# Token normalisation, transposes and expert ranking moved into the attention stage; routing without softmax, one-hots on VectorE

## The diff under test

Mean and variance of batches 0 to 2 are taken as soon as their attention output is added. GpSimd, instead of ScalarE and VectorE, computes their reciprocal square root (a guess from the bits and three Newton steps, 14 small dependent operations) and normalises the tokens. Their transposes, and the logits and ranking of tiles 0 to 3, stand within the attention steps; batch 2's transposes stand ahead of the last attention product. The last output projection and `shared_gate_up` are cut in parts, with logits in between. Experts are chosen from the logits, without a softmax; the pair's weights come later from one exponential of the difference. Slots are split into tile and row by rounding in floating point instead of integer steps; the one-hots are made from half-precision tables, and the product `id_tile` moves from GpSimd to VectorE.

```diff
@@ GpSimd
-            for t in range(NT):
-                pool.wait_ge(S["xhat2_ready"], t + 1)
-                pool.dma_start(xhat_rows[128 * t:128 * t + 128, :], xhat2[:, t, :])...
-            nc.gpsimd.tensor_tensor(id_tile, is_tile, pair_id..., ALU.mult)...
+            for b in range(B - 1):
+                tiles = slice(2 * b, 2 * b + 2)
+                root = rstd[:, tiles]
+                pool.wait_ge(S["mv2"], 2 * b + 2)
+                refine(nc.gpsimd.tensor_scalar(spread, meanvar[:, tiles, 1], EPS, None, ALU.add))
+                refine(nc.gpsimd.tensor_scalar(root.bitcast(I32), spread.bitcast(I32), -0.5, GUESS, ALU.mult, ALU.add))
+                for _ in range(REFINE):
+                    refine(nc.gpsimd.tensor_tensor(square, root, root, ALU.mult))
+                    refine(nc.gpsimd.tensor_tensor(square, square, spread, ALU.mult))
+                    refine(nc.gpsimd.tensor_scalar(square, square, -0.5, 1.5, ALU.mult, ALU.add))
+                    refine(nc.gpsimd.tensor_tensor(root, root, square, ALU.mult))
+                for t in range(2 * b, 2 * b + 2):
+                    nc.gpsimd.tensor_scalar(xhat2[:, t, :], tok[:, t, :], meanvar[:, t, 0:1], rstd[:, t:t + 1],
+                                            ALU.subtract, ALU.mult).then_inc(S["xhat2_ready"], 1)
...
@@ ScalarE, attention steps and after
+                if u == 0 and b >= 2:
+                    tokens_for_experts(b - 2)
-            deviations(NORM_PARTS[0], "mv2", "std2")
-            for b in range(B - 1):
-                tokens_for_experts(b)
-            deviations(NORM_PARTS[1], "mv2", "std2")
-            act.activation(warm, eps_col, ACT.Exp)
-            tokens_for_experts(B - 1)
-            act.activation(prob, logit, ACT.Exp)...
+            tokens_for_experts(2)
+            act.activation(warm, eps_col, ACT.Sqrt)
+            deviations(LAST, "mv2", "std2")
+            act.activation(warm_silu, eps_col, ACT.Silu)
+            shared_silu(0)
+            tokens_for_experts(3)
+            shared_silu(1)
+            act.wait_ge(S["gap_ready"], 1)
+            act.activation(small[:, 1, :], small[:, 0, :], ACT.Exp)...
+            shared_silu(2)
@@ VectorE
+                if u == 3 and b:
+                    statistics(range(2 * b - 2, 2 * b), "stats2", "mv2", ...)
+                    if b == B - 1:
+                        top_two(0)
             normalise(3 * B - 1)
-            normal(NORM_PARTS[0], xhat2, 0, "std2", "rstd2", "xhat2_ready")
             add_attention(B - 1)
+            statistics(LAST, "stats2", "mv2", ...)
+            normal(LAST, xhat2, 0, "std2", "rstd2", "xhat2_last")
+            top_two(1)
...
+            shared_hidden(0)
+            top_two(2)
...
+            shared_hidden(1)
...
+            step(vec.tensor_tensor(is_tile, first_slot_h..., base_h..., ALU.is_equal))
+            vec.tensor_tensor(id_tile, is_tile, pair_id_h..., ALU.mult).then_inc(S["id_tile_ready"], 1)
+            vec.tensor_tensor(is_part, iota_h..., part_h..., ALU.is_equal).then_inc(S["is_part_ready"], 1)
@@ TensorE, attention steps and after
+                if u == 0 and b >= 2:
+                    tokens_for_experts(b - 2)
+                if u == 2 and b == B - 1:
+                    gate_logits(0)
...
+            tokens_for_experts(2)
             attend(3 * B - 1)
-            for b in range(2):
-                tokens_for_experts(b)
-            project_out(B - 1)
-            tokens_for_experts(2)
-            shared_gate_up(0)
-            gate_logits(NORM_PARTS[0])
-            tokens_for_experts(B - 1)
-            gate_logits(NORM_PARTS[1])
-            shared_gate_up(1)
-            rank_and_count()
-            base()
-            shared_gate_up(2)
-            slot_tokens()
-            shared_gate_up(FC)
+            project_out(B - 1, range(0, 2))
+            gate_logits(1)
+            project_out(B - 1, range(2, 3))
+            shared_gate_up(0)
+            tokens_for_experts(3)
+            shared_gate_up(1, range(0, 1))
+            gate_logits(2)
+            shared_gate_up(1, range(1, 2))
+            rank_and_count()
+            base()
+            shared_gate_up(2)
+            shared_gate_up(FC, range(0, 1))
+            slot_tokens()
+            tile_experts()
+            shared_gate_up(FC, range(1, 2))
             shared_down(0)
```

More of the change, by code:

```diff
@@ L58 @@
 EPS = 1e-5
+ROUND = 1.5 * 2 ** 23
+GUESS = float(0x5f3759df)
+REFINE = 3
 HALVES = (range(0, NT // 2), range(NT // 2, NT))
-NORM_PARTS = (range(0, NT - 2), range(NT - 2, NT))
+LOGIT_PARTS = (range(0, 4), range(4, 6), range(6, NT))
+LAST = range(NT - 2, NT)
 QK = QUADS * 128
@@ L63 @@
 FILL_SET = 2
-MEMBER_STEP = 5 + 2 * NT + 3
 def constants():
@@ L206, in program @@
         bproj = carve(C)
[L209 to L214, removed]
+        x2T = carve(B * 2 * N, x_base).rearrange("p (b k n) -> p b k n", b=B, k=2)
+        xhat2 = xhat
+        hid_s = carve(FC * 512, after_xT).rearrange("p (f n) -> p f n", f=FC)
+        assert at[0] <= after_o
+        is_part = carve(NT * TOPK * 64, after_o).bitcast(F16).rearrange("p (s q) -> p s q", s=NT * TOPK)
+        assert at[0] <= xhat_start
+        silu_s = [carve(512, after_xhat), carve(512)]
         weight = carve(NT * TOPK).rearrange("p (t k) -> p t k", t=NT)
@@ L231, in program @@
         slot_f = carve(NT * TOPK)
-        slot_i = carve(NT * TOPK).bitcast(I32)
+        slot_round = carve(NT * TOPK)
+        part_h = carve(NT * TOPK // 2).bitcast(F16)
+        base_h = carve(NT * TOPK // 2).bitcast(F16)
+        over = at_slot.rearrange("p t k e -> p (t k e)")[:, 0:128]
         pair_i = carve(32).bitcast(I32)
         spare = carve(32)
[L235 to L240, removed]
         padded = carve(64).bitcast(BF16)
         ended = carve(32).bitcast(BF16)
-        is_part = carve(NT * TOPK * 64).bitcast(F16).rearrange("p (s q) -> p s q", s=NT * TOPK)
-        is_tile = carve(NT * TOPK * 32).rearrange("p (s q) -> p s q", s=NT * TOPK)
+        is_tile = carve(NT * TOPK * 16).bitcast(F16).rearrange("p (s q) -> p s q", s=NT * TOPK)
         id_tile = carve(NT * TOPK * 16).bitcast(F16).rearrange("p (s q) -> p s q", s=NT * TOPK)
+        assert at[0] <= MAIN - 4 * C
         xg = carve(2 * C, x_base + B * 2 * N).rearrange("p (s c) -> p s c", s=2)
@@ new lines, in _, with store_rows, refine @@
+            nc.gpsimd.tensor_scalar(iota_h, iota, -1.0, None, ALU.mult).then_inc(S["tables_ready"], 1)
+            nc.gpsimd.tensor_scalar(first_slot_h, iota[:, 0:32], float(TILE), None, ALU.mult).then_inc(S["tables_ready"], 1)
+            nc.gpsimd.tensor_copy(pair_id_h, pair_id).then_inc(S["tables_ready"], 1)
+            def store_rows(t):
+                pool.dma_start(xhat_rows[128 * t:128 * t + 128, :], xhat2[:, t, :]).then_inc(S["xhat2_stored"], 16)
+            refined = [0]
+            def refine(instruction):
+                refined[0] += 1
+                instruction.then_inc(S["refined"], 1)
+                pool.wait_ge(S["refined"], refined[0])
@@ new lines, in _ @@
+            for b in range(B - 1):
[12 more added lines that the diff above has]
+                                            ALU.subtract, ALU.mult).then_inc(S["xhat2_ready"], 1)
+                for t in range(2 * b, 2 * b + 2):
+                    pool.wait_ge(S["xhat2_ready"], t + 1)
+                    store_rows(t)
@@ L458, in _ @@
+            for i, t in enumerate(LAST):
+                pool.wait_ge(S["xhat2_last"], i + 1)
+                store_rows(t)
             pool.wait_ge(S["xhat2_stored"], 16 * NT)
@@ L599, in _ @@
                     values(b + 1)
-            deviations(NORM_PARTS[0], "mv2", "std2")
-            for b in range(B - 1):
-                tokens_for_experts(b)
-            deviations(NORM_PARTS[1], "mv2", "std2")
-            act.activation(warm, eps_col, ACT.Exp)
-            tokens_for_experts(B - 1)
[L606 to L609, removed]
+                if u == 0 and b >= 2:
[8 more added lines that the diff above has]
+            act.wait_ge(S["gap_ready"], 1)
+            act.activation(small[:, 1, :], small[:, 0, :], ACT.Exp).then_inc(S["other_ready"], 1)
+            shared_silu(2)
             def columns(t, p):
@@ L742, in shift_queries, with step, per_tile, put @@
                 vec.tensor_tensor(q_shifted[:, g % QUADS], bank[5][:, 0:N], qk_sb[:, g % (2 * QUADS), 0], ALU.add).then_inc(S["shift_ready"], 1)
+            steps = [0]
+            def step(instruction):
+                steps[0] += 1
+                instruction.then_inc(S["route"], 1)
+                dve.wait_ge(S["route"], steps[0])
+            def per_tile(x, n=E):
+                return x.unsqueeze(2).broadcast_to([128, NT, n])
+            def put(instruction):
+                steps[0] += 1
+                instruction.then_inc(S["route"], 1)
+            def top_two(part):
+                tiles = LOGIT_PARTS[part]
+                sl = slice(tiles.start, tiles.stop)
```

(144 more changed lines are left out.)

56 lines of the change are left out of this document (23 added, 33 removed).

## What the kernel has to compute

```python
t = t + _L1_attn_ref(_ln_t(t), ...)          # 4 batches x 256 tokens x 192
t = t + _L1_ffn_ref(_ln_t(t), ...)
# _ln_t: (v - mean) / sqrt(var + 1e-5) over the last axis
# _L1_ffn_ref, _expert(x) = silu(x @ wg_e) * (x @ wu_e) @ wd_e
shared = _expert(xf, swg, swu, swd)
probs = softmax(xf @ w_gate + expert_bias)
topk_p, topk_i = top_k(probs, 2)
topk_p = topk_p / sum(topk_p)
# every token: shared + topk_p[0] * expert[topk_i[0]] + topk_p[1] * expert[topk_i[1]]
```

## The kernel as it stood

| what | value |
|---|---|
| median of 3 runs | 265.21 us |
| profiled execution, its own time | 264.59 us |
| its span in the profile | 262.8 us |
| mean granted clock of TensorE | 0.959 |
| busy: TensorE, VectorE, ScalarE, GpSimd | 90%, 57%, 44%, 22% |
| chain that ended last, by engine | PE 82%, DVE 9%, ACT 4%, issue 2% |

### Its profile

One profiled execution on the slowest core, in us unless ns is written; L12 is line 12 of the kernel. 1 busy time (PEld: TensorE's weight loads), 2 busy tenths in 40 slices (PEclk: granted clock), 3 DMA queues, 4 the chain that ended last, 5 costly groups with the idle time before them and its releaser, 6 DMA issues.

```text
span 262.8 us, 5764 instructions
## 1 busy us (share of the span) xinstructions
PE 235.8 (90%) x1992; PEld 151.6 (58%) x1992; DVE 150.4 (57%) x334; ACT 116.9 (44%) x209; POOL 58.9 (22%) x67
## 2 busy tenths in 40 slices
PE   2999998799999999794998859999999999999872
PEld 2989865556576576462885326455555556555271
DVE  0229576566676676686202883556665656656173
ACT  0362155345535535433313112765755755755313
POOL 7000040000000000001310054255644654651100
PEclk9999999999999999997785988999999999999999
DMA  7935899999600000006510001112112111120164
GB/s 183 236 89 161 239 287 364 312 266 265 170 2 0 2 0 2 0 4 182 178 32 0 0 0 30 32 47 62 45 45 60 46 45 59 46 45 30 48 210 120
DMA packets 25044, 25.91 MB, mean 99 GB/s; under 512 B 5759, under 2 KB 23743, under 8 KB 25023
## 3 DMA queue, kind: packets, MB, share of 16 engines
q1 hardware_dynamic: 20894, 20.44, 28.0%
q0 software_dynamic: 2304, 4.72, 6.3%
q10 hardware_dynamic: 1824, 0.47, 0.9%
HBM read 22.18 MB, written 3.44 MB: 98 GB/s over the span
## 4 chain that ended last, share of the span: by engine, by line
PE 82%; DVE 9%; ACT 4%; issue 2%; DMA 1%; POOL 1%
PE grid L1315 10%; PE grid L1126 9%; PE bank L1343 8%; PE grid L1322 6%; PE grid L1204 5%; PE bank L1065 4%; PE bank L1155 4%; PE bank L1331 3%; PE bank L1140 3%; PE bank L1023 3%; PE bank L1068 2%; PE grid L975 2%; DVE main L735 2%; PE grid L1101 2%; PE grid L1208 2%; PE bank L1111 2%
## 5 line engine op out<-in xcount | busy, mean ns | idle before, releaser
L735 DVE TENSOR_REDUCE main<-grid 128x4 f32<-128x1024 f32 x24 | 29.3, 1224 | 22.0 <-PE grid L1101 22.0
L914 DVE COPY main<-main 128x1152 f32 x41 | 31.4, 766 | 16.9 <-issue 14.7
L626 ACT ACTIVATE main<-down_all 128x576 f32 x42 | 28.5, 684 | 26.9 <-PE bank L1343 25.9
L595 ACT ACTIVATE main<-grid 128x1024 f32<-128x1024 f32 x24 | 24.4, 1023 | 27.9 <-PE grid L1126 27.9
L1315 PE MATMUL grid<-main 128*64 128x384 f32 x160 | 29.7, 488 | 0.3 <-DVE main L898 0.3
L1126 PE MATMUL grid<-main 32*128 32x256 f32 x192 | 26.9, 400 | 1.2 <-ACT main L595 1.2
L1101 PE MATMUL grid<-main 32*128 32x256 f32 x192 | 26.2, 400 | 1.1 <-ACT main L553 1.1
L472 POOL DMA_INDIRECT pair_rows<-main x19 | 20.3, 1068 | 29.0 <-DVE main L904 29.0
L464 POOL DMA_INDIRECT main<-xhat_rows,main x21 | 22.6, 1074 | 17.9 <-PE bank L1303 15.6
L454 POOL DMA_DIRECT2D xhat_rows<-main x8 | 4.5, 574 | 88.5 <-DVE main L724 88.5
L1343 PEld LDWEIGHTS bank<-main 128*64 128x64 f32 x228 | 16.1, 136 | 12.2 <-ACT main L626 8.9
(11 more groups left out here) (181 smaller groups left out, 372.9 us busy)
## 6 DMA issues: line engine op xcount, KB each, us to landing
down_all<-wd SPq DMA_DIRECT2D x16, 288.0 KB, 5.3
main<-wg SPq DMA_DIRECT2D x16, 192.0 KB, 4.1
main<-wu SPq DMA_DIRECT2D x16, 192.0 KB, 3.9
main<-wg SPq DMA_DIRECT2D x16, 96.0 KB, 4.0
main<-wu SPq DMA_DIRECT2D x16, 96.0 KB, 4.0
main<-pair_rows SPq DMA_DIRECT2D x8, 192.0 KB, 4.3
main<-x SPq DMA_DIRECT2D x1, 768.0 KB, 7.9
xhat_rows<-main POOLq DMA_DIRECT2D x8, 96.0 KB, 3.0
```

The source lines that it names most:

```text
L595: act.activation(probs[:, quad % 2, 2 * (n % 2):2 * (n % 2) + 2, :, :].rearrange("p h k n -> p h (k n)"), grid[:, score_banks(n), :], ACT. ...
L626: act.activation(w_dn[:, p, h, :], dn_e(expert(t, h)), ACT.Copy).then_inc(S["w_dn_ready"], 1)
L735: vec.tensor_reduce(negmax[:, g % QUADS, :, col:col + 33:32].rearrange("p q h -> p h q"), grid[:, max_banks(n), :].rearrange("p h (q n) -> ...
L914: vec.tensor_copy(w_gu[:, p, h, :], gu_e(expert(t, h))).then_inc(S["w_gu_ready"], 1)
```

## Expected

Bound: the 45 us between attention and the first expert tile. It becomes 25 us of work plus 7 of idle and half clock, 32, plus 3.5 in attention; about 9.2 us gained from 265.21, so 256.0 us, range 250.5 to 261.0.

## Measured

The kernel now needs 3.6% less time.

The changed kernel takes 255.52 us (median of 4 runs, 255.34 to 256.21) against 265.25 us: the ratio is 0.9638, 95% interval 0.9608 to 0.9668, so 9.7 us are gained. The forecast was 256.0 us. The profiled execution took 255.66 us, its span is 253.9 us and the mean granted clock 0.975.

The account below looks back on a forecast made before the run.

Parts of the forecast that it names:

- 3.6 us leave the stretch: Between attention's end and the first expert tile: logits of four tiles (2.6 us) and two batches' transposes (about 1 us) leave.
- 3.5 us to attention: In attention, where TensorE is busy 68.5 of 74 us: the moved work lengthens it by about 3.5 us.
- 3 us more for GpSimd: Ahead of the last attention product: batch 2's transposes wait for GpSimd, 3 us idle, which also brings half clock back.
- The strongest way to slower: Small GpSimd operations near 1 us each: last attention product waits 12 us more, not 3; about 267 us; slower 0.08.
- the wait of 2.85 us: TensorE's wait behind GpSimd's 3.03 us one-hot product, expected to shrink as that becomes a half-precision VectorE operation.
- remaining gaps: Up to the first expert tile: 4 us for remaining gaps and half clock, the wait for the first gather among them.

## Looking back

### Why the total was right and the account behind it in part wrong

**Main cause.** TensorE's work from the end of attention to the first expert tile did not shrink: 35.8 us at full speed before, 35.7 us after. What went are waits, 8.9 to 3.3 us, and time lost to half clock, 8.9 to 4.2 us. They went in the main because TensorE's list behind attention was cut so that other work fills nearly every wait: projection in two parts, shared products in halves, logits between. With that order alone undone the kernel took 262.48 us, so 7.0 of the 9.7 us were lost again (0.7% of the 3.6% stayed). With all early work undone (normalisation on GpSimd, transposes and logits within attention) and that order kept, it took 256.13 us, and 3.2% of the 3.6% stayed. So the early work that the change is named after gained next to nothing in sum: its normalisation on GpSimd is worth 4.3 us (256.13 against 251.85 us, both with transposes and logits behind attention), and the early transposes and logits cost 3.7 us (255.52 against 251.85 us). The ranking without softmax, the rounding and the half-precision tables stayed in every run: what they gain, and whether the order needs that ranking, was not tried.

**Bound and size: right.** The prediction took the stretch as 29 us of full-speed work and 16 us of waits and half clock, and expected 7 us of those to remain. Measured up to the first tile, they fell from 17.7 to 7.5 us (the sums run from the tenth attention product). Behind the last attention product full-speed work fell from 28.4 to 25.8 us, where 25 were put. It foresaw 256.0 us; 255.52 were measured.

**Moving work into attention: taken as neutral, and it costs.** The prediction let 3.6 us leave the stretch and added 3.5 us to attention, with 3 us more for GpSimd. The transposes of batches 0 and 1 cost nothing there: the tenth attention product starts at 111.24 us against 111.21. But the logits stand between dependent steps, and at 118.4 us, soon after them, the granted clock fell from 1.0 to 0.5 until 128.6 us:

```profile
117.50:118.25 0.75, 0.75 (x14) 0.68 (x12) 0.75 (x6) 0.04 (x1) 0.00 (x0) 1.00 0.00 0
118.50:128.50 10.00, 8.22 (x51) 4.06 (x48) 3.69 (x20) 4.76 (x6) 5.82 (x18) 0.50 0.39 122
```

The logits also hold up GpSimd: VectorE takes batch 2's mean and variance behind an operation that waits 2.16 us for TensorE behind the logits, and GpSimd starts 7.2 us behind the tenth attention product, against 5.0 us in the profiles with the logits put back, alone or with the transposes; in both the steps of attention behind them keep the full clock. The last product came 5.4 us later, the sum predicted for it was 6.5. With the transposes and logits put back behind attention the kernel took 251.85 us, 3.7 us less than the change as made. That early work is a loss was no part of the prediction. What the logits and what batch 2's transposes cost of it stays open: with the logits alone put back the times spread from 253.6 to 257.6 us.

**GpSimd: waits right in kind, half in size.** The 14 small operations, for which there was no row, follow each other about every 0.28 us, about 3.9 us in all, and the two normalisations take 1.0 us each (estimate 1.1). TensorE waited 1.42 us for them where 3 were put, but only because it came late itself, with logits and half clock ahead of the wait: with the logits alone put back the profile has 3.41 us. The strongest way to slower asked for 1 us an operation and was nowhere near. With eight of the fourteen left out the kernel took 255.23 us, no difference that can be seen: the last product starts 1.0 us earlier, but the projection behind it runs at half clock for longer (2.91 us instead of 2.12).

**The one-hot product on VectorE: no saving.** The prediction counted its move from GpSimd, and half precision, among the things that shorten the wait of 2.85 us. The wait did fall to 0.26 us, but because 1.8 us of shared products were put in front of it; with these behind it again it was 1.95 us. With the product back on GpSimd the kernel took 255.58 us. The chain from tile one-hots to slot products is 3.0 us with the product on VectorE and 3.2 us with it on GpSimd, because the row one-hots take VectorE 2.28 us with 16-bit operands and took 2.27 us with 32-bit ones (VectorE's timeline, before and after):

```profile
151.84 2.27 DVE L870 TENSOR_TENSOR main<-cf,main 128x2048 f16<-128x2048 f32 x1
144.72 2.28 DVE L910 TENSOR_TENSOR main<-main 128x2048 f16<-128x2048 f16 x1
```

The Trainium skill, "VectorE: DVE Perf Modes", section "What auto-detection actually checks", lets a two-input operation run at double rate only where every tensor is 16-bit with step 1 or -1; one input here repeats a single value along the row, and the trace agrees, at 2.28 us for 2,048 columns.

**Given back in the loop.** From the first tile's products to the last the expert loop took 79.6 us after and 78.2 us before, with the same 78.0 us of TensorE's work at full clock. Waits of TensorE for ScalarE's copies ahead of the down products are new; the list of TensorE's waits in the loop of the kernel after (total, times, longest) has them first:

```profile
PE bank L1418 <- ACT main L681: 1.3, 4, 0.4
```

The prediction had the loop unchanged; why ScalarE runs closer there was not tried.

So the total came out right in part by luck. Attention grew by 5.4 us where 6.5 were put, the part behind it took 28.9 us where 29 were put, and the loop gave back 1.4 us where nothing was put. Losses that were set too high (GpSimd, remaining gaps) made up for ones left out (half clock that began in attention ahead of the wait for GpSimd, the loop).

### What to carry to other kernels

Where an engine that sets the end works through its list in order, ask of every wait what could stand in front of it: cutting a block in halves and putting independent work between moved 7 us here, while no work was saved. Moving work earlier into a stretch that is itself a chain of short dependent steps can cost more than it frees; price it by the delay of the last link, not by its own length. And re-check the granted clock after each step: in the kernel before, from the tenth attention product to the first expert tile, half clock cost as much as all the waits, 8.9 us each.

### What the runs showed of the hardware

The granted clock also fell while TensorE was not waiting. Windows of the kernel with all early work undone: the twenty-four 16-column products start at 126.76 us, TensorE is busy without a gap, and within them, near 128.6 us, the clock goes from 1.0 to 0.5:

```profile
126.38:128.50 2.12, 2.12 (x17) 2.00 (x17) 0.00 (x0) 0.04 (x1) 0.96 (x2) 1.00 0.90 321
128.75:135.00 6.25, 6.25 (x17) 4.16 (x16) 2.39 (x11) 1.34 (x2) 0.16 (x1) 0.50 0.01 2
```

In the kernel before it fell at 135.4 us within such a run, too. But it is no fixed consequence: in the profile of the kernel with only TensorE's early work put back, the same run goes through at full clock:

```profile
124.28:127.55 3.27, 3.27 (x28) 3.12 (x27) 0.00 (x0) 0.97 (x2) 0.00 (x0) 1.00 0.82 264
```

What decides between the two was not settled. The other kind of fall is there too: in the kernel before, the clock fell at 121.7 us within the wait of 2.54 us ahead of the first transposes.

GpSimd's operations on 128x2 elements take 0.19 to 0.24 us each, and about 0.28 us from start to start with a semaphore between them.
